# The third chunk of x in scaled 16-bit halves, and its x1 joined by adding transfers

## The edit

`WIDE` goes from 3 to 2, so chunk 2 is computed from float16 halves scaled like the later chunks. The float16 weights are therefore made earlier: the high halves by ACT in pairs 1 and 2 (before: 1 to 3), the low halves by DVE all in pair 2 (before: 2 to 4). The scale of chunk 2 is computed at the start of pair 2; those of later chunks move from ahead of a pair's `gates` to behind them and its first `candidate`. The low half of x moves from the start of an odd pair to the end of the even pair before it, ahead of the search for the next chunk's largest value. Chunk 2 leaves `DIRECT`. The two slots of `XS` are swapped, the splitting of L1's weights keeps its pairs (`SPLITS = 6`), and the three condition products come one pair later. The diff, without the lines that only swap the slots of `XS` for the first chunk:

```diff
 FLOOR1 = 2.0 ** -40
-WIDE = 3
+WIDE = 2
+SPLITS = 6
 EARLY = NCH - 2
...
         W1_SPLIT = (W1H, W1F, W1I)
+        W1_TURNS = {1: (0, 1), 2: (2,)}
 
...
 
-        DIRECT = (0, 1, 2, NCH - 3, NCH - 1)
+        DIRECT = (0, 1, NCH - 3, NCH - 1)
 
...
         C_STAGE = {1: CR, 2: CH, 0: CZ}
-        C_PAIR = {13: 1, 17: 2, 21: 0}
+        C_PAIR = {14: 1, 18: 2, 22: 0}
 
...
 
-            r, s = divmod(q - 2 * WIDE, 4)
+            r, s = divmod(q - SPLITS, 4)
             return (r, s) if 0 <= r < 6 else (None, None)
 
         def scaled_turn(q):
 
             r, s = split_turn(q)
+            return ([W1S + 2, W1S] if q == 1 else [W1S + 1, XS0 + WIDE] if q == 2 else []) + ([r] if s == 1 else []) \
+                + ([X1] if q == NQ - 4 else []) \
+                + ([CS0] if q == 7 else []) + ([CS0 + 1 + C_SCALE[q]] if q in C_SCALE else [])
+
+        def scaled_late(q):
+
             c = (q + 3) // 2
-            return ([W1S + 2, W1S] if q == 1 else [W1S + 1] if q == 2 else []) + ([r] if s == 1 else []) \
-                + ([XS0 + c] if q % 2 and WIDE <= c < NCH else []) + ([X1] if q == NQ - 4 else []) \
-                + ([CS0] if q == 7 else []) + ([CS0 + 1 + C_SCALE[q]] if q in C_SCALE else [])
-
-        SCALED = [i for q in range(NQ) for i in scaled_turn(q)]
+            return [XS0 + c] if q % 2 and WIDE < c < NCH else []
+
+        SCALED = [i for q in range(NQ) for i in scaled_turn(q) + scaled_late(q)]
 
...
                     load_stage(SPLIT[q - 4])
-                if q == 2 * WIDE:
+                if q == SPLITS:
 
...
                 if c < WIDE:
-                    act.activation(XS[:, c % 2, 0], by_k(xbuf[c % 3]), ACT.Copy).then_inc(s_xhi, 1)
+                    act.activation(XS[:, (c + 1) % 2, 0], by_k(xbuf[c % 3]), ACT.Copy).then_inc(s_xhi, 1)
                     return
...
                     w1_magnitudes(W1I)
-                if 1 <= q <= 3:
-                    w1x_hi(q - 1)
+                for i in W1_TURNS.get(q, ()):
+                    w1x_hi(i)
                 r, s = split_turn(q)
...
 
-                    if c < WIDE + 2:
+                    if c < 4:
                         dve.wait_ge(s_mm[2], 4 * WIDE)
...
                 if c < WIDE:
-                    dve.tensor_tensor(XS[:, c % 2, 1], by_k(xbuf[c % 3]), XF[:, c % 2, 0], ALU.subtract).then_inc(s_xlo, 1)
+                    dve.tensor_tensor(XS[:, (c + 1) % 2, 1], by_k(xbuf[c % 3]), XF[:, (c + 1) % 2, 0], ALU.subtract).then_inc(s_xlo, 1)
                 else:
...
                 c, h = divmod(q, 2)
-                if h == 1 and c + 1 < NCH:
-                    x_lo(c + 1)
                 if q in C_PAIR:
...
                     early_lo()
-                if 2 <= q <= 4:
-                    w1x_lo(q - 2)
+                for i in scaled_late(q):
+                    exponent(i)
+                if q == 2:
+                    w1x_lo(0)
+                    w1x_lo(1)
                 r, s = split_turn(q)
...
                     x_largest(2)
+                if h == 0 and c + 1 < NCH:
+                    x_lo(c + 1)
+                if q == 2:
+                    w1x_lo(2)
                 if h == 0 and 1 <= c < NCH - 2:
...
                             pe.wait_ge(s_xlo, c)
-                        v, y = (W, XS[:, c % 2]) if c < WIDE else (WH1, XH[c % 2])
+                        v, y = (W, XS[:, (c + 1) % 2]) if c < WIDE else (WH1, XH[c % 2])
                         op = pe.matmul(ps[b][:, :], v[:, g, wp, k, e * P:(e + 1) * P], y[:, xp, k, :], start=n == 0, stop=n == 11)
```

More of the change, by code:

```diff
@@ L626, in _ @@
                 act.wait_ge(d_x0[k], 16)
-                act.activation(XS[:, 0, 0, k], by_k(xbuf[0])[:, k], ACT.Copy).then_inc(s_x0hi, 1)
+                act.activation(XS[:, 1, 0, k], by_k(xbuf[0])[:, k], ACT.Copy).then_inc(s_x0hi, 1)
             for i in range(1, len(W1_PIECES)):
@@ L991, in _ @@
                 dve.wait_ge(s_x0hi, k + 1)
-                dve.tensor_tensor(XS[:, 0, 1, k], by_k(xbuf[0])[:, k], XF[:, 0, 0, k], ALU.subtract).then_inc(s_x0lo, 1)
+                dve.tensor_tensor(XS[:, 1, 1, k], by_k(xbuf[0])[:, k], XF[:, 1, 0, k], ALU.subtract).then_inc(s_x0lo, 1)
             for i in range(1, len(W1_PIECES)):
```

## The computation

```python
x = x + L0(x, cond)          # x: 64 x 128 x 512, gated linear recurrence over time
x = x + L1(cond, x)          # GRU with 128 steps, z, r and h gates

# L0
f = sigmoid(x @ W_f.T + b_f);  i = sigmoid(x @ W_i.T + b_i)
f_n, i_n = f / (f + i + EPS), i / (f + i + EPS)
L = cumsum(log(f_n + EPS));    new = i_n * (x @ W_h.T + b_h)
hidden = cumsum(exp(L_last - L_previous) * new) + exp(L) * cond
```

## Where the time went without the edit

| what | value |
|---|---|
| time, median of 3 | 1507.63 us (1507.54 to 1507.99) |
| profiled execution | 1507.41 us, its span 1505.6 us |
| PE busy | 1499.5 us (100%) |
| DVE busy | 1259.6 us (84%) |
| ACT busy | 1173.0 us (78%) |
| PE products from XS and W (fp32r) | x432 |
| PE products from XH and WH (float16) | x1872 |
| granted TensorE clock, all slices | 9 tenths or more |
| chain that ended last | PE 99%, of it line 1553 33% |

### Profiler output for the unedited kernel

One profiled execution on the slowest core, in us unless ns is written; L12 is line 12 of the kernel. 1 busy time (PEld: TensorE's weight loads), 2 busy tenths in 40 slices (PEclk: granted clock), 3 DMA queues, 4 the chain that ended last, 5 costly groups with the idle time before them and its releaser, 6 DMA issues.

```text
span 1505.6 us, 54107 instructions
## 1 busy us (share of the span) xinstructions
PE 1499.5 (100%) x22917; PEld 1173.5 (78%) x22917; DVE 1259.6 (84%) x2548; ACT 1173.0 (78%) x2726; POOL 315.4 (21%) x332
## 2 busy tenths in 40 slices
PE   9999999999999999999999999999999999999998
PEld 7874444444444467779999999999999999999998
DVE  7999999999999887777877787778887887776677
ACT  7989999999999835767777777777777777867444
POOL 1100112111110014322222222222222222222222
PEclk9999999999999999999999999999999999999999
DMA  5156465565638979533333333333333333320000
GB/s 199 40 157 194 90 192 140 133 160 142 182 87 133 143 113 102 72 53 23 49 20 48 48 21 48 42 27 47 21 47 48 20 49 20 49 41 3 32 32 31
DMA packets 545106, 116.61 MB, mean 77 GB/s; under 512 B 520160, under 2 KB 527200, under 8 KB 536160
## 3 DMA queue, kind: packets, MB, share of 16 engines
q1 hardware_dynamic: 537424, 82.14, 31.4%
q0 software_dynamic: 7008, 30.41, 11.0%
q10 hardware_dynamic: 432, 0.59, 0.1%
HBM read 66.47 MB, written 33.55 MB: 66 GB/s over the span
## 4 chain that ended last, share of the span: by engine, by line
PE 99%; DVE 0%; issue 0%; ACT 0%; DVEq 0%
PE ps L1553 33%; PE ps L1618 22%; PE ps L1655 20%; PE ps L1667 15%; PE ps L1639 6%; PE ps L1571 2%; PE ps L1510 0%; PE ps L1520 0%; PE ps L1584 0%; DVE ST L1382 0%; DVE AR L1349 0%; ACT ST L943 0%; DVE RL L1439 0%; DVE HL L981 0%; DVE HL L1486 0%
## 5 line engine op out<-in xcount | busy, mean ns | idle before, releaser
L1553 PE MATMUL ps<-XH,WH 128*128 128x512 f16 x1872 | 404.7, 379 | 0.0
L1553 PEld LDWEIGHTS ps<-XH,WH 128*128 128x128 f16 x1872 | 182.9, 98 | 220.2 <-issue 0.3
L1655 PE MATMUL ps<-HL,U 128*128 128x64 f16 x6112 | 219.8, 193 | 0.6 <-ACT ps L775 0.6
L1779 POOL TENSOR_TENSOR ST<-ST 128x256 f32<-128x256 f32 x126 | 114.5, 908 | 491.1 <-ACT ST L935 491.1
L1667 PE MATMUL ps<-HL,U 128*128 128x64 f16 x4064 | 213.9, 206 | 0.0
L1655 PEld LDWEIGHTS ps<-HL,U 128*128 128x128 f16 x6112 | 203.6, 98 | 7.1 <-ACT ps L775 0.7
L1667 PEld LDWEIGHTS ps<-HL,U 128*128 128x128 f16 x4064 | 183.1, 98 | 0.1
L1655 PEld LDWEIGHTS ps<-RL,U 128*128 128x128 f16 x4064 | 135.1, 98 | 6.1 <-issue 0.8
L1655 PE MATMUL ps<-RL,U 128*128 128x64 f16 x4064 | 139.2, 193 | 0.0
L903 ACT ACTIVATE ST<-ps,dn 128x128 f32<-128x128 f32 x252 | 78.1, 360 | 70.4 <-PE ps L1667 70.4
L950 ACT ACTIVATE HL<-ST 128x128 f16<-128x128 f32 x208 | 53.3, 302 | 80.4 <-DVE ST L1478 80.4
(11 more groups left out here) (215 smaller groups left out, 3116.4 us busy)
## 6 DMA issues: line engine op xcount, KB each, us to landing
x_scratch<-AR SPq DMA_DIRECT2D x16, 1024.0 KB, 5.3
AR<-in_x POOLq DMA_DIRECT2D x15, 1024.0 KB, 8.1
AR<-HB POOLq DMA_DIRECT2D x11, 1024.0 KB, 7.0
raw<-x_scratch SPq DMA_DIRECT2D x88, 128.0 KB, 4.4
out_y<-raw SPq DMA_DIRECT2D x11, 1024.0 KB, 4.1
raw<-in_x SPq DMA_DIRECT2D x10, 1024.0 KB, 7.4
ST<-in_x SPq DMA_DIRECT2D x5, 1024.0 KB, 7.2
out_y<-AR SPq DMA_DIRECT2D x4, 1024.0 KB, 4.2
```

The lines of the kernel that those rows point to most:

```text
L1553: op = pe.matmul(ps[b][:, :], v[:, g, wp, k, e * P:(e + 1) * P], y[:, xp, k, :], start=n == 0, stop=n == 11)
L1655: pe.matmul(ps[b][:, col:col + B], U[:, g, half, k, e * P:(e + 1) * P], S[:, k, 0], start=opens, stop=False, skip_group_check=True)
L1779: pool.tensor_tensor(zc, zc, Hst[(t + 1) % 2], ALU.mult).then_inc(s_zch, 1)
```

## Timing with the edit

Run time stayed within half a per cent, down by 0.17%.

The changed kernel takes 1505.19 us (median of 20 executions, 1504.93 to 1507.46), the kernel before 1507.76 us (20 executions, 1507.49 to 1508.26): ratio 0.9983, 95% interval 0.9977 to 0.9989. That is 2.57 us less, where 1.57 us was forecast. The profiled executions took 1505.04 and 1507.41 us, with spans of 1503.2 and 1505.6 us.

A forecast was written before the change was run, and what follows sets the result against it. PE alone was taken to set the time where the change acts; 1507.63 us less 1.57 us for chunk 2's float16 products, with nothing added for the other parts, gave 1506.1 us, range 1504.9 to 1508.0 us.

The forecast's parts named there:

- The rate: Chunk 2's 144 products on PE: going from fp32r, 227.1 ns, to float16, 216.2 ns, takes off 1.57 us.
- The deadlines at chunk 2: DVE's low halves at chunk 2: x ready near 71.9 us, weights near 74.2 us, each some 2 us early.
- The gates behind: Gates after chunk 2's low halves: start about 5 us late, given back later; PSUM banks have more room than this.
- The 0.54 us before the first stays: Gap on PE ahead of the first condition product: claimed to remain at 0.54 us after the change.
- the move of the condition products one pair later: Condition products on PE, shifted by a pair: claimed to cost PE nothing.
- The adding transfers "cost PE nothing": Adding transfers brought by the change: claimed to cost PE nothing.
- two `finish` operations less: DVE's work: two `finish` operations claimed to go as well, no size given.
- The slower outcome, 4 us of waits: Pair 2: ACT's high halves delay DVE, both deadlines missed, PSUM banks held, PE waits 4 us, 1510.1 us; chance of slower 0.11.

## Looking back

### Why the prediction was off by one term

The prediction was that the kernel becomes slightly faster, 1506.1 us, because one chunk's products run at the float16 rate and nothing else on the path changes. The direction was right. The measured 1505.19 us lies within the forecast range, 1504.9 to 1508.0 us, but near its lower end, and nothing had been named that would make the gain larger than the rate: that it lies inside is owed to the width of the range. The likeliest time was 0.9 us too high, and the main reason is one step.

- **The rate, right.** An fp32r product was put at 227.1 ns and a float16 one at 216.2 ns, 144 of them 1.57 us apart. In the chains of waits of the two kernels the chunks' products differ by 1.59 us. Between two condition products the changed kernel makes 288 products in 62.16 us, 215.8 ns each. The Trainium skill, in "TensorE: Matmul & The Clock Gate", section "Wait — 56ns, not 53.3ns?", gives 215.7 ns from start to start for 512 columns at the full clock; the trace agrees.
- **The deadlines at chunk 2, right.** The low half of x was expected at 71.9 us for 74.2 us, and the last low half of weights at 74.2 us for 76.0 us. They came at 72.55 and 74.82 us, wanted at 74.34 and 76.07 us; the spare time was 1.8 and 1.2 us and not 2 us. The gates behind were expected about 5 us late, with room enough in the PSUM banks; they were 5.3 us late, and no bank made TensorE wait. How little room this was is shown by the kernel that makes the low half of x behind the search for the largest value: TensorE stood for 2.45 us, the granted clock then fell to 0.50 for some 3 us, and the kernel took 1509.96 us.
- **"The 0.54 us before the first stays", wrong.** The prediction kept this gap ahead of the first condition product in the sum without giving a reason, beside a profile row that names no releaser, and put the move of the condition products one pair later at nothing. It was a wait for VectorE's low half of the condition weights, which ended at 214.61 us, 0.07 us ahead of the first weight load. One pair later it is long ready. This takes away 0.54 us of wait, and at the first and the second condition product the 0.16 us by which a product that doesn't wait overlaps the one ahead: 0.86 us in the chain. With only this move made in the kernel before, the time went from 1507.61 to 1506.79 us (every execution below the lowest of the kernel before) and the wait was gone from the trace; with only this move undone in the changed kernel, the time was 1506.52 us and waits of 0.59 and 0.13 us were back.
- **The adding transfers "cost PE nothing", right, and their relief of VectorE, two `finish` operations less, was named but given no price.** With chunk 2's x1 added up by VectorE again, TensorE lost 0.30 us to a bank that VectorE had not emptied, and the kernel took 1506.04 us, 1.57 us less than the kernel before where the changed one takes 2.57 us less (0.5 us of this difference is in the spans of the traces, the rest is open). This is not a third gain to be added to the other two: in the chunk phase of the changed kernel no such wait stands, and none stood before. The 0.30 us are a wait that the relief avoids.
- **The slower outcome, 4 us of waits, did not come.** ACT's earlier high halves did not make VectorE miss either deadline. Two parts of the change were not tried by themselves: the later place of the scales behind the gates, and the swapped slots of `XS`.

The main cause of the measured outcome: 2.39 us in the traces, of which 1.59 us is the float16 rate of 144 products and 0.86 us the condition products that no longer wait, less 0.06 us of later start. The medians differ by 2.57 us; the 0.18 us between the two figures is open, and less than the 0.46 us by which the starts of single traces scatter.

### What to carry to other kernels

A small gap on a saturated engine that the profile puts down to "issue" should be checked against what the instruction reads: if a producer on another engine ends just ahead of it, it can be a wait, and moving the consumer one turn later shows it. Where two engines both run full, a faster first engine is only worth its gain if every deadline of the second is listed, inputs and banks to be emptied alike; here the input deadlines had 1.8 and 1.2 us of room, and a bank with about 1.3 us of room was late with two more additions on VectorE. A part of a change that looks like mere alignment of turns can hold a third of its gain.

### What the runs showed of the hardware

When TensorE had stood for 2.45 us, after 66 us without a gap, the granted clock went from 1.00 (2.4 GHz) to 0.50 (1.2 GHz; 78.50 to 81.50 us, where the wait had ended at 77.11 us) and back, which cost another 1.7 us. Of the 11 executions of that kernel nine have a mean granted clock of 0.999 or 0.998 and were at least 1.3 us above the two that have 1.0. The wait of 0.54 us at the first condition product of the kernel before was not followed by a clock below 1.00 (1.00 in all windows up to 246 us), nor was that of 0.59 us in the changed kernel with the condition products put back (1.00 in all windows from 200 to 300 us). The one execution of the changed kernel at 1507.46 us, 2.3 us above its median, has a mean granted clock of 0.999 over the span where the other 19 have 1.0; it has no trace, so what preceded it is open.

The fourth product of the kernel started at 7.80, 7.86, 8.07 and 8.26 us in four traces whose code is the same up to there but for the slots that `XS` uses, which sets a floor of about 0.5 us for what a single trace's span can tell. The chain leads in two of them through TensorE's first 12 products, which took 4.81 us where the start was 7.80 us and 5.30 us where it was 8.26 us, and in the other two through a load of weights, which landed at 5.07 us (start 7.86 us) and 5.28 us (8.07 us). The 288 products between two condition products took 62.16 or 62.17 us all eight times in the same four traces.
